# Second attention's last chunk moved ahead of the last feed-forward's first group, and that feed-forward's matrix products dealt out in single pieces

## The edit

In the attention's last steps, chunk 2's second transposition (`turn_out(2)`) moves from unit 14 to unit 15, where it stands behind the last `shift` and `values(14)` on TensorE, and its copy (`copy_out(2)`) moves from ahead of the last exponentials to behind them on ScalarE. In `end`, TensorE takes the last values ahead of the first group's transpositions and chunk 3's `turn_back` ahead of chunk 2's projection. Its `turn_out(3)` then stands ahead of the expansion, of which two pieces stand ahead of `project_out(3)` and two behind it. The first group's four contractions stand one at a time between the transpositions and expansions of the groups behind it. ScalarE copies chunk 3 ahead of all GELUs of the first group, and splits the second group's GELUs two and two, where it was three and one. VectorE normalises chunk 3 first after copying its heads, and adds chunk 3's result ahead of the second group's `dve_apply`. No instruction is added or taken away.

```diff
--- before.py
+++ after.py
@@ -1252,11 +1252,11 @@
         count = self.groups[n][1]
         return self.down_banks[n][:, 0:count * DIM].rearrange("p (t c) -> p t c", t=count)
 
-    def pe_expand(self, pe, n):
+    def pe_expand(self, pe, n, pieces=range(HT)):
 
         tokens, norm = self.norm.tokens(n), self.norm
         pe.wait_ge(norm.xt_ready, n + 1)
-        for j in range(HT):
+        for j in pieces:
             hid = slice(j * P, (j + 1) * P)
             pe.matmul(self.up(n, j), self.w["sign1"][:, hid], norm.xt_hi[:, tokens], start=True, stop=False)
             done = pe.matmul(self.up(n, j), self.w["sign1"][:, hid], norm.xt_lo[:, tokens], start=False, stop=True)
@@ -1663,25 +1663,27 @@
                 turn_inter(1)
             if c > 0 and r == 1:
                 turn_back(c - 1)
-            if c > 0 and r == (2 if c == CHUNKS - 1 else 3):
+            if c > 0 and r == 3:
                 turn_out(c - 1)
             if c > 1 and r == 0:
                 project_out(c - 2)
 
         def end():
+            values(UNITS - 1)
             f2.norm.pe_turn(pe, 0)
-            values(UNITS - 1)
+            turn_back(3)
             project_out(2)
-            turn_back(3)
-            f2.pe_expand(pe, 0)
             turn_out(3)
+            f2.pe_expand(pe, 0, range(0, 2))
             project_out(3)
+            f2.pe_expand(pe, 0, range(2, HT))
+            f2.pe_contract(pe, 0, range(0, 1))
             f2.norm.pe_turn(pe, 1)
-            f2.pe_contract(pe, 0, range(0, 1))
+            f2.pe_contract(pe, 0, range(1, 2))
             f2.pe_expand(pe, 1)
-            f2.pe_contract(pe, 0, range(1, 2))
+            f2.pe_contract(pe, 0, range(2, 3))
             f2.norm.pe_turn(pe, 2)
-            f2.pe_contract(pe, 0, range(2, HT))
+            f2.pe_contract(pe, 0, range(3, HT))
             f2.pe_expand(pe, 2)
             f2.pe_contract(pe, 1)
             f2.pe_contract(pe, 2)
@@ -1752,8 +1754,6 @@
             c, r = unit_of(v)
             if v == 5:
                 inter_exps(0)
-            if v == UNITS - 1:
-                copy_out(c - 1)
             exps(v)
             if v == 0:
                 round_qk(1)
@@ -1767,19 +1767,18 @@
                 inter_exps(1)
             if c > 0 and r == 0:
                 copy_heads(c - 1)
-            if c > 0 and r == 3 and v < UNITS - 1:
+            if c > 0 and r == 3:
                 copy_out(c - 1)
 
         def end():
             f2.norm.act_hi(act, 0)
             act.activation(warm[:], ident[:, 0:1], ACT.Gelu)
-            f2.act_gelu(act, 0, range(0, 2))
             copy_out(3)
-            f2.act_gelu(act, 0, range(2, HT))
+            f2.act_gelu(act, 0)
             f2.norm.act_hi(act, 1)
-            f2.act_gelu(act, 1, range(0, 3))
+            f2.act_gelu(act, 1, range(0, 2))
             f2.norm.act_hi(act, 2)
-            f2.act_gelu(act, 1, range(3, HT))
+            f2.act_gelu(act, 1, range(2, HT))
             f2.act_gelu(act, 2)
 
         begin()
@@ -2006,13 +2005,13 @@
 
         def end():
             copy_last_heads()
+            normalise(3)
             f2.norm.dve_lo(dve, 0)
             add_out(2)
             dve.wait_ge(out_added, 3)
             f2.norm.dve_moments(dve, 1)
-            normalise(3)
+            add_out(3)
             f2.norm.dve_apply(dve, 1)
-            add_out(3)
             dve.wait_ge(out_added, 4)
             f2.norm.dve_moments(dve, 2)
             f2.norm.dve_lo(dve, 1)
```

## What the kernel has to compute

```python
# x: (8, 512, 128) float32; one sequence of 512 tokens per core
x = x + attn_a(layernorm(x))       # 16 heads of 64, rotary and Fourier terms, full softmax
x = x + ffn(layernorm(x))
x = x + attn_b(layernorm(x))       # 16 heads of 8, chunks of 128 tokens
x = x + ffn(layernorm(x))          # the same feed-forward weights again

def attn_b(x):                     # q, k, v of shape (heads, 4 chunks, 128 tokens, 8)
    intra = softmax(q @ k.T * scale) @ v             # inside each chunk
    inter = softmax(causal(q @ k_means.T * scale)) @ v_means
    return (intra + inter) @ wo.T + bo

def ffn(x):                        # 128 -> 512 -> 128, weights alpha * sign(w)
    h = gelu(x @ bw1.T + b1)
    return h @ bw2.T + b2
```

## The kernel as it stood

| what | value |
|---|---|
| time before, median of 3 runs | 179.94 us (179.64 to 180.02) |
| time of the profiled execution | 179.84 us |
| its span, slowest core (core 0) | 178.0 us |
| spans of cores 0 to 7 | 178.0, 176.7, 175.9, 177.5, 176.2, 176.8, 177.3, 177.0 us |
| busy share of the span, core 0 | PE 90%, DVE 83%, ACT 73%, POOL 55% |
| granted TensorE clock, core 0, 161 to 169 us | 1.00 |
| granted TensorE clock, core 0, 169 to 171, 171 to 173 and 173 to 175 us | 0.69, 0.50, 0.95 |
| granted TensorE clock, core 6, 169 to 171 and 171 to 173 us | 0.55, 0.60 |
| granted TensorE clock, the other six cores, 161 to 175 us | 1.00 |

### One profiled run, no edit

The page is one execution under the profiler, slowest core; times in us unless marked ns, Lnnn a source line. Parts: engine busy times, 40 slices in busy tenths (PEclk is TensorE's granted clock), DMA queues, the critical chain, the costliest instruction groups (busy, mean ns, idle before and its releaser), DMA issues.

```text
span 178.0 us, 6427 instructions; the slowest of 8 cores (175.9 to 178.0 us)
## 1 busy us (share of the span) xinstructions
PE 160.3 (90%) x2650; PEld 116.2 (65%) x2650; DVE 148.3 (83%) x278; ACT 130.4 (73%) x209; POOL 97.3 (55%) x102
## 2 busy tenths in 40 slices
PE   7996789899899899889999999899996898998684
PEld 7632447577586676667777888787773555765484
DVE  3889999889999999999998999747559879697521
ACT  3338758889999999999999978772584555465743
POOL 0346598799989989999999562103311111003220
PEclk9999999999999999999999999999999999999969
DMA  4899021131131230220310000000000000000001
GB/s 126 276 301 285 9 55 39 46 76 35 24 78 25 46 76 4 61 66 0 81 46 4 2 4 4 0 4 0 4 0 0 4 0 6 0 4 0 4 0 59
DMA packets 6308, 8.24 MB, mean 46 GB/s; under 512 B 1734, under 2 KB 3559, under 8 KB 6280
## 3 DMA queue, kind: packets, MB, share of 16 engines
q1 hardware_dynamic: 6136, 7.57, 16.0%
q10 hardware_dynamic: 144, 0.26, 0.5%
HBM read 4.42 MB, written 0.26 MB: 26 GB/s over the span
## 4 chain that ended last, share of the span: by engine, by line
DVE 36%; PE 31%; ACT 13%; issue 13%; POOL 2%; DMA 2%; DVEq 0%; ACTq 0%; POOLq 0%
DVE ah_neg_max L1114 11%; DVE ah_pt_lo L1122 8%; ACT m_banks L872 5%; PE m_banks L1281 4%; ACT ah_pt_hi L881 3%; DVE ah_cos_part L1083 2%; PE m_banks L670 2%; PE m_banks L1552 2%; PE m_banks L1577 2%; DMA m_x_all<-in_x 2%; PE m_banks L1563 2%; PE m_banks L653 2%; PE m_banks L756 1%; DVE aw_w_lo L268 1%; ACT ah_qk_full L889 1%
## 5 line engine op out<-in xcount | busy, mean ns | idle before, releaser
L1122 DVE TENSOR_TENSOR ah_pt_lo<-m_banks,ah_pt_hi 128x1024 f16<-128x1024 f32 x32 | 38.9, 1217 | 2.9 <-ACT ah_pt_hi L881 2.9
L1114 DVE TENSOR_REDUCE ah_neg_max<-m_banks 128x2 bf16<-128x1024 f32 x32 | 38.9, 1214 | 0.1
L872 ACT ACTIVATE m_banks<-m_banks 128x1024 f32<-128x1024 f32 x32 | 32.6, 1020 | 5.8 <-PE m_banks L653 5.8
L881 ACT ACTIVATE ah_pt_hi<-m_banks 128x1024 f16<-128x1024 f32 x32 | 32.8, 1024 | 0.9
L712 PE MATMUL m_banks<-ah_v_hi,ah_pt_hi 128*128 128x65 f16 x256 | 26.6, 195 | 0.6 <-DVE ah_heads_out L1131 0.2
L712 PEld LDWEIGHTS m_banks<-ah_v_hi,ah_pt_hi 128*128 128x128 f16 x256 | 23.1, 97 | 5.5 <-issue 3.4
L713 PE MATMUL m_banks<-ah_v_lo,ah_pt_hi 128*128 128x64 f16 x256 | 26.5, 192 | 0.0
L714 PE MATMUL m_banks<-ah_v_hi,ah_pt_lo 128*128 128x65 f16 x256 | 26.4, 193 | 0.0
L541 POOL TENSOR_TENSOR ah_sin_part<-aw_four,ah_sin_part 128x512 f32<-128x512 f32 x15 | 19.2, 1283 | 8.0 <-DVE ah_sin_part L1097 7.1
L713 PEld LDWEIGHTS m_banks<-ah_v_lo,ah_pt_hi 128*128 128x128 f16 x256 | 23.4, 98 | 0.1
L714 PEld LDWEIGHTS m_banks<-ah_v_hi,ah_pt_lo 128*128 128x128 f16 x256 | 23.4, 97 | 0.0
(11 more groups left out here) (235 smaller groups left out, 412.6 us busy)
## 6 DMA issues: line engine op xcount, KB each, us to landing
ah_sin_part<-ah_qk_full SPq DMA_DIRECT2D x48, 64.0 KB, 2.1
p_w_raw<-in_w_a SPq DMA_DIRECT2D x1, 768.0 KB, 9.3
aw_wo<-in_wo_a SPq DMA_DIRECT2D x1, 512.0 KB, 9.1
p_w_raw<-in_w_a SPq DMA_DIRECT2D x2, 192.0 KB, 4.3
p_w_raw<-in_w_a SPq DMA_DIRECT2D x1, 384.0 KB, 7.1
m_x_all<-in_x ACTq DMA_DIRECT2D x1, 256.0 KB, 3.4
aw_cos<-in_cos SPq DMA_DIRECT2D x1, 256.0 KB, 5.1
aw_sin<-in_sin SPq DMA_DIRECT2D x1, 256.0 KB, 5.3
```

The source lines that it names most:

```text
L872: act.activation(turned[:, u % 2, :, :, :], turned[:, u % 2, :, :, :], ACT.Exp, scale=A_SCALE).then_inc(exp_ready, 1)
L881: act.activation(pt_hi[:, u, :, :, :], turned[:, u % 2, :, :, :], ACT.Copy).then_inc(pt_hi_ready, 1)
L1114: dve.tensor_reduce(neg_max[:, u, :], scores[:], AX.X, ALU.max, negate=True).then_inc(max_ready, 1)
L1122: dve.tensor_tensor(pt_lo[:, u, :, :, :], turned[:, u % 2, :, :, :], pt_hi[:, u, :, :, :], ALU.subtract).then_inc(pt_split, 1)
```

## Forecast, written ahead of the run

No engine is full; a serial chain through VectorE, TensorE and ScalarE sets the end. Shorter chain and rarer clock fall take the slowest span from 178.0 to about 176.5 us: 179.94 - 1.5 = 178.4 us, range 177.3 to 179.6 us.

## On the chip

Change in run time: -1.1%.

The change made the kernel faster, as forecast: 178.01 us (177.87 to 178.10, four executions) against 179.94 us before, a ratio of 0.9894 with a 95% interval of 0.9857 to 0.993.

The account below looks back on a forecast made before the run.

Parts of the forecast that it names:

- the fall in TensorE's clock: From the second expansion's start to the last sum's end: the low clock level cost core 0 1.45 us, expected mostly gone.
- the account of the slowest core: Core 0 would save 2.4 us, core 3 without a fall only 1.0 us; slowest span from 178.0 to about 176.5 us.
- the shorter chain: Chunks 2 and 3 into the last feed-forward: the last sum comes about 1.0 us earlier at full clock.
- The last heads: Their copy, with the last shift and last exponentials, comes about 0.8 us earlier, the transposition now standing behind the shift.
- chunk 3's copy on ScalarE: At 166.92 us before, it gains about 1.4 us, bounded by the GELU table load near 165.5 us.
- The first group's GELUs: On ScalarE they end where they did, as half the first expansion waits for chunk 3's projection.
- The second expansion: The second group's expansion on TensorE starts at about 168.8 us, where it started at 169.60 us.
- the third at 170.7 us: The third group's expansion on TensorE was put at 170.7 us.
- its share of the metric: The clock's part of the slowest span: core 0 at 178.0 us against core 3, without a fall, at 177.5 us.
- fewer gaps on TensorE remove the fall: TensorE has fewer gaps ahead of the last stretch, so the clock fall of 1.45 us is mostly gone.
- The way to the other side: A gap ahead of the second expansion brings the 1.45 us fall, the order yields nothing: about 180.9 us; slower 0.08.

## Afterwards

### Why the prediction was right

The measured time, 178.01 us, lies inside the range of 177.3 to 179.6 us and 0.4 us below the forecast of 178.4 us. The gain of 1.93 us has two causes, and both were in the forecast: the serial chain that ends the kernel became 1.06 us shorter on every core, and the fall in TensorE's clock, which had lengthened the slowest core of most executions, became rare (about 0.8 us, an estimate whose working stands below). What missed is the account of the slowest core, in two steps named below.

- **The main cause, the shorter chain: right, and its size was right.** The forecast was about 1.0 us at full clock. From the start of the first group's moments to the last sum's end a core at full clock needed 14.11 us before and 13.05 us after, 1.06 us less, and a second set of executions of the changed kernel repeated it within 0.01 us. On the same chip the kernel before with extra matmuls in TensorE's gaps, where hardly any clock fell, took 179.48 us, and the changed kernel took 178.53 us.
- **The steps of that term.** The last heads were forecast 0.8 us earlier (measured 0.81 us), chunk 3's copy on ScalarE 1.4 us earlier and bounded by the GELU table load (1.49 us; it starts at 165.34 us, right behind the load of 1.28 us and the short activation that follows). The first group's GELUs were forecast to end where they did, and did: 168.10 us before, 168.12 us after. The second expansion was forecast at 168.8 us and started at 168.66 us, the third at 170.7 us and started at 170.59 us.
- **The clock: right in kind, its share of the time read off one execution.** The fall in clock cost a core 1.45 us, as forecast from a comparison of two cores. But its share of the metric was put at 0.5 us, since in the one profiled execution another core without a fall was only 0.5 us faster. The step that failed is that one execution was taken for all. In 47 executions of the kernel before, 119 of 376 core records (one core in one execution) had the fall: every execution had at least one core with it, and in 38 of the 47 the slowest core was one of them. An estimate from these records: with 1.45 us taken off the span of every core that had the fall, the slowest span of an execution becomes 0.8 us shorter on average. A run agrees: with six extra matmuls in TensorE's gaps and no other change, the kernel before went from 180.29 to 179.48 us, 0.8 us. Its interval is wide, though (ratio 0.9929 to 1.0, 0 to 1.3 us), so that 0.5 us was too little is likely and not shown.
- **Which core is slowest, and where: partly luck.** The metric was forecast to pass to core 3 with a span of about 176.5 us. It passed to core 2 with 176.2 us. Core 3 had begun the last stage at 161.44 us before, and core 2 began it at 161.17 us after. That 0.27 us arose ahead of the changed stage, so the order of the stage did not make it; it is most of what the profiled execution gained beyond the forecast. In the second set the changed kernel took 178.53 us beside 180.26 us for the kernel before, 1.73 us less.
- **That fewer gaps on TensorE remove the fall: right, but how busy is busy enough stays open.** In the 4 us that end where the second group's expansion starts, TensorE was busy 2.11 us on core 0 before, and the clock fell just behind that start (the matmuls lengthen from 0.22 to 0.31 us within 0.4 us). It was busy 3.42 us after the change and 3.40 us with the gaps filled, and the granted clock stayed at the level of 2.4 GHz. The extra matmuls change only how busy TensorE is, the chain's length stayed at 14.11 us, and the records with a fall went from 76 of 224 to 1 of 80: that shows the cause. After the whole change 2 of 72 records still had a fall. But the busy time of those 4 us does not decide it. Core 2 before was busy the same 2.11 us and kept its clock. In the changed kernel with chunk 3's steps put back behind the first group's it was 2.61 us, and none of 80 records had a fall. In the changed kernel with the last shift put back behind the transposition, the clock fell earlier in the stage on one core of eight, with TensorE busy 2.83 us of the 4 us before. The Trainium skill, page "TensorE: Matmul & The Clock Gate", section "What's actually happening", says that the gate follows how busy TensorE has recently been and is not aligned with the kernel's start. The traces agree with the first by the run with the extra matmuls. They are compatible with the second: the same program's fall hit cores 1 and 4 in one execution and cores 0, 3, 5 and 6 in the next.
- **The way to the other side, a gap in a new place that pulls the clock down: not in this kernel, but real.** The forecast had put it ahead of the second expansion. With the last shift put back behind the transposition and the rest of the change kept, TensorE waited 0.54 us ahead of chunk 3's transposition, and on core 2 of the profiled execution the clock fell there, for a loss of 2.3 us. The time was 180.30 us, the same as before, although seven of the eight cores of the profiled execution had kept 0.32 us of the order's gain.

The parts of the change work along one chain. The last shift first, done alone, brings the heads 0.81 us earlier, but passes on only 0.43 us, since chunk 3's copy then waits behind two GELUs. Chunk 3 ahead of the GELUs is worth 0.41 us beside the rest of the change (13.46 to 13.05 us). The contractions and GELUs in smaller portions are worth 0.21 us of the chain (13.26 to 13.05 us), which the times do not resolve: 178.53 us without and 178.53 us with. The trace puts these 0.21 us on the order of the GELUs, since the transposition that the third group's rounding reads starts 9.19 us from the start of the moments without the smaller portions and 9.20 us with them; whether the portions of the contractions are needed beside it was not tried. For the clock, either of the last two parts was enough beside the first: 15 of 72 core records had a fall with the last shift first alone, none of 80 when the smaller portions were added, and none of 72 when chunk 3's steps were moved ahead instead.

The Trainium skill, page "ScalarE: Activation LUTs", section "What ACT_TABLE_LOAD costs", gives about 1283 ns for a table load. The traces agree: 1.28 us in every kernel here. In the changed kernel the transposition that feeds chunk 3's copy has ended at 165.11 us, and the copy starts at 165.34 us, behind the load and the short activation. They are what still holds it, so its gain of 1.49 us cannot grow while the load stands where it does.

### What to carry to other kernels

Where serial chains of small operations cross several engines, look for an instruction that waits in front of one that is ready, and swap them; then follow the gain to the next list, since 0.81 us won by the order on TensorE became 0.43 us behind ScalarE until that list was reordered too. Take the origin of time at a common event just ahead of the changed stage: lengths then agree to some 0.03 us between cores, while the starts of that stage differ by up to 1.7 us. When the metric is the slowest of eight cores, price a disturbance that hits some cores and not others over many executions, and by an experiment that removes it alone.

### What was unexpected of the hardware

In the changed kernel with the last shift put back behind the transposition, the clock fell on core 2 at the end of a wait of 0.54 us, with TensorE busy 1.41 of 2.00 us from 163 to 165 us, and then stayed at the level of 1.2 GHz for about 7 us, although in the records TensorE was busy throughout at that level. The other seven cores of the execution, with the same waits, kept the full clock; what separates the cores is not shown by these runs. At the lower level the pairs of 128x128 matmuls of the transposition took 0.65 us instead of 0.44 us.
